# Two cross-attentions on one core: each head of a pair on its own half of TensorE's rows, and the maxima's rows placed by transfers

### What does this kernel compute?

```python
# layer 0, after a layernorm of x; 16 heads of 16
q, k = rope(heads(x @ Wq)), rope(heads(ctx @ Wk));  v = heads(ctx @ Wv)
out = softmax(q @ k.T / 4) @ v            # 256 queries x 120 keys
x = x + tanh(g_xattn[0]) * (out @ Wo + bo)
# layer 1
q, k, v = qn @ Wq.T, kn @ Wk.T, vn @ Wv.T # of layernorms with gain and bias
x = x + tanh(g_xattn[1]) * ((softmax(q @ k.T / 4) @ v) * sigmoid(qn @ Wg.T + bg)) @ Wo.T
```

### What was edited?

Each head now has 64 rows of its own: 48 for its q or k parts, two for its maximum (high and low), the rest zero. k is not masked and not doubled. A pair of heads is two matmuls, on rows 0 to 49 and 64 to 113, into two PSUM banks. The maxima's pass uses 48 rows per head and has 32 matmuls of 120 columns where it had 16 of 240. VectorE reduces two banks with one instruction, and ScalarE exponentiates two banks with one. The maxima's rows go from mt to q2 by four small transfers per batch, in place of VectorE's spread; k's matching rows are set to 1.0 once.

```diff
-        qx = sb("qx", [P, NT, NP, 96], BF16)
-        kx = sb("kx", [P, NP, 96], BF16)
+        qx = sb("qx", [P, NT, H, 64], BF16)
+        kx = sb("kx", [P, H, 64], BF16)
-        k2 = sb("k2", [P, 2, H, S], BF16)
+        k2 = sb("k2", [P, 2, NP, S], BF16)
-        mt = sb("mt", [2 * H, N], BF16)
+        mt = sb("mt", [2 * H, 2, N], BF16)
# SyncE, per batch
+                    act3.wait(sp, b, "mt")
+                    for part in range(2):
+                        for e in range(2):
+                            row, rows = 64 * e + 3 * HD + part, slice((2 * part + e) * NP, (2 * part + e + 1) * NP)
+                            nc.sync.dma_start(q2[row:row + 1, b.par, :, :], mt[rows, b.par, :]).then_inc(a_mrow[b.par], 16)
# VectorE, spread: gone
-                    act2.wait(dve, b, "mt")
-                    nc.vector.tensor_copy(q2[96:128, b.par, :, :], mt[:, :].unsqueeze(1).to_broadcast([2 * H, NP, N])).then_inc(dve2.sem, 1)
# VectorE, maxima: eight of this form become four of that
-                    nc.vector.tensor_reduce(mneg[:, 0, 4:8],
-                                            ps_m[:, 1, 0:4 * S].rearrange("p (h s) -> p h s", s=S), AX_X, ALU.max, negate=True).then_inc(dve2.sem, 1)
+                    nc.vector.tensor_reduce(mneg[:, 0, :, 4:8],
+                                            ps_e[:, :, 0:4 * S].rearrange("p e (c s) -> p e c s", s=S), AX_X, ALU.max, negate=True).then_inc(dve3.sem, 1)
# ScalarE, exponentials: eight become four
-                    nc.scalar.activation(probs[0:S, 4:6, :].rearrange("p h n -> p (h n)"), ps_e[0:S, 0, :],
-                                         ACT.Exp, scale=SCALE).then_inc(act3.sem, 1)
+                    nc.scalar.activation(probs[0:S, 4:8, :].rearrange("p (j e) n -> p e j n", e=2),
+                                         ps_m[0:S, :, :].rearrange("p e (j n) -> p e j n", j=2), ACT.Exp, scale=SCALE).then_inc(act4.sem, 1)
# first attention, ScalarE: two masked copies of k become one
-                    nc.scalar.activation(k2[0:96, b.par, :, :].rearrange("p (c j) s -> p c j s", j=2)[:, :, 0, :], ...,
-                                         ACT.Copy, scale=pairmask[0:96, 0:1]).then_inc(act1.sem, 1)
...
+                    nc.scalar.activation(k2[:, b.par, :, :].rearrange("p c s -> p (c s)"), ps_d[:, 0:NP * S // 2].bitcast(BF16), ACT.Copy).then_inc(act2.sem, 1)
# TensorE, maxima
-                    for j in range(2):
-                        last = nc.tensor.matmul(ps_m[:, 1, j * 2 * S:(j + 1) * 2 * S], q2[0:96, b.par, 6 + j, 0 * P:1 * P],
-                                                k2[0:96, b.par, 12 + 2 * j:14 + 2 * j, :].rearrange("p j s -> p (j s)"),
-                                                start=True, stop=True)
+                    for c in range(4, 8):
+                        for row, e in ((0, 0), (64, 1)):
+                            last = nc.tensor.matmul(ps_e[:, e, (c - 4) * S:(c - 4 + 1) * S], q2[row:row + 3 * HD, b.par, c, 0 * P:1 * P],
+                                                    k2[row:row + 3 * HD, b.par, c, :], start=True, stop=True)
# TensorE, scores
-                    for j in range(2):
-                        last = nc.tensor.matmul(ps_e[0:S, 1, j * N:(j + 1) * N], k2[:, b.par, 14 + j, :], q2[:, b.par, 7, :],
-                                                start=True, stop=True)
+                    landed(pe, a_mrow, b, 4)
+                    for j in range(2):
+                        for row, e in ((0, 0), (64, 1)):
+                            last = nc.tensor.matmul(ps_m[0:S, e, j * N:(j + 1) * N], k2[row:row + 3 * HD + 2, b.par, 2 + j, :],
+                                                    q2[row:row + 3 * HD + 2, b.par, 2 + j, :], start=True, stop=True)
# first attention: one more step in the pipeline
-            filled(eng, step, 9, 12, also)
+            filled(eng, step, 10, 12, also)
```

More of the change, by code:

```diff
@@ L296, in attention_first @@
         s_low = sem(tag + "low")
+        a_mrow = [sem(f"{tag}mrow{i}") for i in range(2)]
         s_fold = sem(tag + "fold")
@@ L507, in step @@
+                b = at(7)
+                if b is not None:
+                    landed(act, e_sent[1], at(9), NT)
+                    dve7.wait(act, b, "enm")
+                    for t in range(NT):
+                        last = nc.scalar.activation(e_xn[:, b.par, t, 0:D], x1[:, b.par, t, :], ACT.Identity, bias=e_nmr[:, t:t + 1], scale=e_rstd[:, t:t + 1])
+                    last.then_inc(act7.sem, 1)
                 b = at(5)
@@ new lines, in step @@
+                b = at(5)
+                if b is not None:
+                    pe5.wait(dve, b, "tb1")
+                    nc.vector.reciprocal(rsum[:, 1, :], ps_c[:, :].rearrange("p (h e) -> p h e", e=VW)[:, :, HD]).then_inc(dve5.sem, 1)
+                b = at(0)
+                if b is not None:
+                    gp0.wait(dve, at(1), "ve")
+                    dve0.wait(dve, b, "bn")
+                    nc.vector.memset(tick[:, :], 0.0)
+                    for t in range(NT):
+                        last = nc.vector.bn_aggr(mv[:, t, :], stats[:, t, :])
+                    last.then_inc(dve0.sem, 1)
@@ L869, in step @@
             def step(at):
+                b = at(4)
+                if b is not None:
+                    act4.wait(pe, b, "ex1")
+                    for j in range(2):
+                        for row, e in ((0, 0), (64, 1)):
+                            last = nc.tensor.matmul(ps_m[0:S, e, j * N:(j + 1) * N], k2[row:row + 3 * HD + 2, b.par, 6 + j, :],
+                                                    q2[row:row + 3 * HD + 2, b.par, 6 + j, :], start=True, stop=True)
+                    last.then_inc(pe4.sem, 1)
@@ L875, in step @@
                     last.then_inc(pe5.sem, 1)
+                b = at(4)
+                if b is not None:
+                    act4.wait(pe, b, "ex0")
+                    for j in range(2):
+                        for row, e in ((0, 0), (64, 1)):
+                            last = nc.tensor.matmul(ps_e[0:S, e, j * N:(j + 1) * N], k2[row:row + 3 * HD + 2, b.par, 4 + j, :],
+                                                    q2[row:row + 3 * HD + 2, b.par, 4 + j, :], start=True, stop=True)
+                    last.then_inc(pe4.sem, 1)
@@ new lines, in step @@
+                b = at(4)
+                if b is not None:
+                    act4.wait(pe, b, "ex3")
+                    for g in (0, 1):
+                        for j in range(GH):
+                            last = nc.tensor.matmul(ps_m[j * VW:(j + 1) * VW, 0, (g % 2) * N:(g % 2 + 1) * N],
+                                                    v1[0:S, b.par, GH * g + j, :], probs[0:S, GH * g + j, :], start=True, stop=True)
+                    last.then_inc(pe4.sem, 1)
+                b = at(3)
@@ L886, in step @@
                 b = at(3)
                 if b is not None:
-                    act2.wait(pe, b, "ex3")
-                    for j in range(2):
-                        last = nc.tensor.matmul(ps_e[0:S, 1, j * N:(j + 1) * N], k2[:, b.par, 14 + j, :], q2[:, b.par, 7, :],
-                                                start=True, stop=True)
+                    freed(pe, (act4, at(4), "raw0"), (act4, at(4), "ex3"), (act4, at(4), "ex1"), (dve2, b, "top0"))
+                    for c in range(0, 4):
+                        for row, e in ((0, 0), (64, 1)):
+                            last = nc.tensor.matmul(ps_m[:, e, (c - 0) * S:(c - 0 + 1) * S], q2[row:row + 3 * HD, b.par, c, 1 * P:2 * P],
+                                                    k2[row:row + 3 * HD, b.par, c, :], start=True, stop=True)
@@ L921, in step @@
[L921 to L930 removed]
+                    dve3.wait(pe, b, "m_lo")
@@ L973, in step @@
-                b = at(3)
-                if b is not None:
-                    act3.wait(pe, b, "ex4")
-                    for j in range(2):
-                        last = nc.tensor.matmul(ps_e[0:S, 0, j * N:(j + 1) * N], k2[:, b.par, 12 + j, :], q2[:, b.par, 6, :],
-                                                start=True, stop=True)
-                    last.then_inc(pe3.sem, 1)
                 b = at(7)
@@ L1020, in step @@
+                    for j in range(2):
+                        for row, e in ((0, 0), (64, 1)):
+                            last = nc.tensor.matmul(ps_e[0:S, e, j * N:(j + 1) * N], k2[row:row + 3 * HD + 2, b.par, 0 + j, :],
+                                                    q2[row:row + 3 * HD + 2, b.par, 0 + j, :], start=True, stop=True)
                     last.then_inc(pe3.sem, 1)
-                b = at(0)
+                b = at(5)
                 if b is not None:
-                    gp0.wait(pe, b, "xl")
-                    freed(pe, (dve7, at(7), "ewh"), (act7, at(7), "exf"), (dve8, at(8), "efound"), (dve0, at(1), "rope_q"))
+                    act5.wait(pe, b, "ot")
@@ L1210, in step @@
                 if b is not None:
+                    dve1.wait(sp, at(2), "norm")
```

(108 more changed lines are left out.)

1492 lines of the change are left out of this document (607 added, 885 removed).

### Where does the old version spend its time?

The page is one execution under the profiler, slowest core; times in us unless marked ns, Lnnn a source line. Parts: engine busy times, 40 slices in busy tenths (PEclk is TensorE's granted clock), DMA queues, the critical chain, the costliest instruction groups (busy, mean ns, idle before and its releaser), DMA issues. The chain is left out here.

```text
span 2094.1 us, 52285 instructions
## 1 busy us (share of the span) xinstructions
PE 1772.0 (85%) x16125; PEld 1466.0 (70%) x16125; DVE 1468.2 (70%) x4237; ACT 1433.4 (68%) x2754; POOL 1017.5 (49%) x1358
## 2 busy tenths in 40 slices
PE   4888999999728999999982999999999278778876
PEld 2667777767517999999971787878787156666665
DVE  5888888888534323332322898888888489999995
ACT  5888889888623444444432677777776189999997
POOL 3446667667542222222225777777773033333332
PEclk8989999999958999999995999999999689999999
DMA  5415333332223222222224455454542211211121
GB/s 168 152 47 162 123 106 102 109 117 92 81 86 87 85 85 89 90 85 85 89 69 101 99 111 118 110 117 110 117 111 59 82 36 61 72 63 60 60 65 46
DMA packets 190845, 194.23 MB, mean 93 GB/s; under 512 B 33344, under 2 KB 180416, under 8 KB 189696
## 3 DMA queue, kind: packets, MB, share of 16 engines
q1 hardware_dynamic: 166144, 157.94, 24.5%
q0 software_dynamic: 24576, 34.62, 8.1%
HBM read 118.20 MB, written 74.30 MB: 92 GB/s over the span
## 5 line engine op out<-in xcount | busy, mean ns | idle before, releaser
L1904 POOL TENSOR_TENSOR e_h_lo<-e_h 128x256 bf16<-128x256 f32 (+1 forms) x213 | 130.1, 611 | 340.8 <-DVE e_h L2003 340.8
L2003 DVE TENSOR_TENSOR e_h<-e_s,e_ps_ab 128x256 f32<-128x256 f32 (+1 forms) x213 | 89.4, 420 | 290.3 <-ACT e_s L1920 290.2
L2020 PE MATMUL e_ps_ab<-e_xt_hi,k_w_hi 128*128 128x256 bf16 (+1 forms) x852 | 233.4, 274 | 0.1
L2020 PE MATMUL e_ps_ab<-e_xt_hi,k_w_lo 128*128 128x256 bf16 (+1 forms) x852 | 233.2, 274 | 0.0
L2020 PE MATMUL e_ps_ab<-e_xt_lo,k_w_hi 128*128 128x256 bf16 (+1 forms) x852 | 233.1, 274 | 0.0
L1920 ACT ACTIVATE e_s<-e_ps_ab 128x256 f32<-128x256 f32 (+1 forms) x213 | 81.3, 382 | 152.4 <-PE e_ps_ab L2020 152.4
L1927 ACT ACTIVATE e_yo<-e_ps_y,e_xe 128x256 f32<-128x256 f32 x142 | 59.5, 470 | 112.7 <-PE e_ps_y L2020 112.7
L2476 PE MATMUL f_ps_h<-f_qh,f_w_q 128*128 128x256 bf16 x512 | 121.4, 279 | 9.3 <-DVE f_y L2378 3.4
L2209 POOL TENSOR_TENSOR f_y<-f_y,f_tmp 128x510 f32<-128x510 f32 x32 | 40.5, 1264 | 180.9 <-DVE f_y L2351 180.9
L2476 PE MATMUL f_ps_h<-f_ql,f_w_q 128*128 128x256 bf16 x512 | 121.4, 279 | 0.0
L1286 POOL DMA_INDIRECT a_xa<-back_rows,a_where x64 | 108.8, 1700 | 16.3 <-issue 16.3
(11 more groups left out here) (441 smaller groups left out, 6727.7 us busy)
## 6 DMA issues: line engine op xcount, KB each, us to landing
e_xe<-sent_rows SPq DMA_DIRECT2D x71, 272.0 KB, 2.8
back_rows<-e_yo SPq DMA_DIRECT2D x71, 256.0 KB, 2.1
x_rows<-a_x SPq DMA_DIRECT2D x64, 256.0 KB
a_xa<-in_x SPq DMA_DIRECT2D x32, 256.0 KB, 4.5
a_xt<-in_xT SPq DMA_DIRECT2D x32, 256.0 KB
a_xr<-in_x SPq DMA_DIRECT2D x32, 256.0 KB
a_xa<-x_rows SPq DMA_DIRECT2D x32, 256.0 KB, 3.2
x_rows<-a_xa SPq DMA_DIRECT2D x32, 256.0 KB
```

The source lines that it names most:

```text
L1904: nc.gpsimd.tensor_tensor(h_lo[0:k, b.par, c, :], h[0:k, b.par, c, :], h_hi[0:k, b.par, c, :], ALU.subtract).then_inc(mg.sem, 1)
L2003: nc.vector.tensor_tensor(h[0:k, b.par, c, :], s[0:k, c, :], ps_ab[0:k, c, N:2 * N], ALU.mult).then_inc(mh.sem, 1)
L2020: last = nc.tensor.matmul(to, left, right, start=(i == 0), stop=(i == len(terms) - 1))
```

### What were the times without the change?

| | |
|---|---|
| median of three runs | 2096.9 us |
| profiled execution, its own time | 2095.93 us |
| its span in the trace | 2094.1 us |
| TensorE matmul busy | 1772.0 us, 85% |
| VectorE busy | 1468.2 us, 70% |
| ScalarE busy | 1433.4 us, 68% |
| GpSimd busy | 1017.5 us, 49% |
| mean granted TensorE clock | 0.949 |

### What happened to the run time?

About level: a run takes 0.42% more time than it did.

The changed kernel takes 2106.7 us (median of 10 runs, 2102.55 to 2111.1) against 2097.9 us before on the same chips: ratio 1.0042, 95% interval 1.003 to 1.0053. It is slower by 0.4%, where 2017 us was forecast. The profiled execution has a span of 2100.3 us (2094.1 before).

What follows compares the result with a forecast made beforehand. It took mutual waits of nearly full engines to bound the first attention and TensorE the second. 2097 - 45 (first attention) - 42 (second) + 7 (pipeline ends) = 2017 us, range 1960 to 2075.

Steps and rivals of the forecast that it cites:

- the transfers of the maxima's rows take a few us, inside a step: First attention: the small transfers of the maxima's rows take a few us within a step; no term in the sum.
- adds about 7 us at its ends: First attention: its longer pipeline costs about 7 us more at the ends, entered as +7 us.
- -1.3 us per batch: Second attention: overlapping row groups in the scores save 0.8 us, the maxima's short matmuls 0.5 us; -42 us over 32 batches.
- 16.7 to 15.3 us per batch: First attention: a batch shrinks by 1.4 us as ScalarE loses about 1.9 us and VectorE gets fullest; -45 us in all.
- full to 86%: First attention: VectorE becomes the fullest engine at 13.2 us; at the old 86% share a batch takes 15.3 us.
- strongest way to a slower kernel: Second attention: row groups don't overlap, 16 added matmuls cost 0.103 us each, +53 us; 2135 us in all; slower 0.15.

### Why was the prediction wrong?

The forecast was 2017 us, 80 us faster; the change measured 2106.7 us against 2097.9, a ratio of 1.0042. What it said of the work taken away was right, what it said of the path was not. The main cause is the order of SyncE's list in the first attention.

**The step that failed first: "the transfers of the maxima's rows take a few us, inside a step", so nothing was charged for them.** SyncE's instructions go out in the order of its list. The change puts the four transfers, which wait for ScalarE's transposed maxima, at the end of the step, and the next batch's loads stand behind them. So x arrived late: VectorE waited 59.7 us for it in the first attention, where the kernel before never did; that is 1.45 us in each steady batch and 31.6 us in the fill, and TensorE waited behind VectorE for a PSUM bank. With the same four transfers issued behind the loads, and nothing else changed, the kernel took 2071.2 us, ratio 0.9856 to the kernel before: 1.9%, 39 us, hung on their place in the list, which is what turned a faster kernel into a slower one. In the traces the first add came 3.9 us earlier with the transfers moved, the next six intervals shrank from 116.8 to 100.8 us, and each steady batch by 0.67 us.

**The longer pipeline "adds about 7 us at its ends": the ends cost 37 us more than before.** The first batch's residual add, which the new lags put one step later, came 13.4 us later, about the length of a step, which the 7 us undercounted; the next six intervals were 10.4 us longer, which moving the transfers gives back; the last four were 13.2 us longer. That last part has a cause of its own in the new lags: the second scatter of a batch now stands in the same step as ScalarE's write of the rows that reuse its buffer, one step later than before, and in the drain ScalarE waited 24.0 us for the scatter's landing (12.5 us before). With buffers of their own for the batches of the drain the last four intervals fell from 66.3 to 52.7 us and the ratio from 1.0042 to 0.9967; together with the moved transfers it was 0.9751, 2054.0 us. How much of the 13.4 us at the start belongs to the added step alone was not tried; with the transfers moved 9.5 us of it remain.

**Second attention, "-1.3 us per batch" from side-by-side matmuls: -0.42 us.** The overlap is real: eight matmuls of the maxima, 48 rows and 120 columns each, take 0.22 us, and 0.42 us when each takes all 128 rows. But TensorE pays at each passage from full rows to half rows and back, and the new order makes six such passages per batch. The forecast had no term for it. With all matmuls on 128 rows, where no two can overlap, a batch took 14.80 us instead of 14.53, so of the 1.5 us that the overlap should give (1.7 us if it halved the time) 0.27 us were left. With two of these groups put side by side, one passage less, a batch took 14.24 us. That puts a passage, in and out together, at 0.20 to 0.29 us. The Trainium skill, "TensorEngine Tiling (Array Packing)", section Tiling Modes, says that changing the tiling mode, not just the tile, drains TensorE, and that different tiles can load weights and multiply in parallel. The times of this trace agree with both; that it is a drain which takes them no run here can show.

**First attention, "16.7 to 15.3 us per batch".** The interval after was 15.36 us, but the one before was 16.0: 18 batches counted in 300 us took in slow steps of the fill. So only 0.7 us of the 1.4 lay between the true interval and the forecast's 15.3 us, and 0.65 us was gained. With the transfers moved the interval was 14.7 us, 1.3 us less than before: nearly the size forecast, but by luck, since it was reckoned from a wrong start and by the wrong engine. The forecast let VectorE set the pace, full to 86%; once x is in time TensorE is the fullest, busy for 245 of 250 us, VectorE for 225.

**The other side.** The forecast's strongest way to a slower kernel, row groups that don't overlap, is not what happened. The right rival was a load behind a wait in an in-order list, and it stood in the diff. Nor do the causes found reach the forecast: with the transfers moved, buffers for the drain and one passage less, the kernel took 2045.6 us, ratio 0.972, where 2017 us is 0.962. The rest is mostly the second attention, which by then gained 0.71 us per batch (14.95 to 14.24) and not 1.3.

Where the profiled executions differ, the changed kernel against the one before: fill +13.4 and +10.4, first attention's steady part -13.6, its drain +13.2, what follows up to the experts -1.3, from there to the end of the second attention -14.6, feed-forward -1.3: +6.2 us of span, 2094.1 to 2100.3.

### What carries over to other kernels?

When a transfer that waits for late work joins an engine that also issues loads, look at what stands behind it in that list before costing the transfer itself: 4 KB transfers cost 39 us here by their place alone. A software pipeline's fill and drain have to be counted batch by batch from one instruction's starts, and a new lag checked for a buffer that is now freed in the same step that needs it. Half-row matmuls pay in long runs: here a group of eight saved 0.20 us and each run between full rows cost 0.20 to 0.29 us, so put those groups next to each other.

### What did the runs show of the hardware that was not expected?

- A passage of TensorE from full rows to half rows and back costs 0.20 to 0.24 us (an estimate: six per batch in the second attention, 1.2 to 1.4 us), and one less gave 0.29 us per batch. Within half rows, 48-row matmuls of 120 columns start every 28 ns on average (8 in 0.22 us), at 128 rows every 52 ns (8 in 0.42 us), both at a granted clock of 1.00.
- The same instructions can take over 10 us more in another profile. The changed kernel's first attention made its 28th residual add at 537.7 us; in another series it came at 547.8 us in a kernel that is the same up to there, and at 552.1 us in one that differs up to there in the buffers of batches 25 and later alone. With the transfers behind the loads the 28th add came at 503.7, 504.9 and 506.0 us in three profiles of two series. Whether the late load, the chip or the single execution makes the difference isn't shown: there is one profile of each kernel.
- In the drain a wait and a lower clock stand together. From 550 to 600 us TensorE was busy for 33 of 50 us and the granted clock was 0.70 in the changed kernel (1.00 from 250 to 500 us), a mix of the 2.4 and 1.2 GHz levels; with buffers of their own for the normalised rows it was busy for 40 us at 0.86. The output product that takes 1.99 us in the steady part took 3.56 us there, shortly after 5.2 us in which TensorE waited for the normalised rows:

```profile
584.33 3.56 PE L823 MATMUL a_ps_d<-a_wo,a_ot 128*128 128x256 f32 x8
```
